# A vision transformer layer in float32: narrow layer norm statistics, 1/deviation in the rotation tables, rotation from PSUM, and one half's attention ahead of the other's

## The chip, the core and the metric

The kernel runs on one core of a Trainium2 chip. The metric is the device time of one execution in microseconds (us), the median of several runs.

## What is computed

One tower layer over 16 images of 96x96, cut to what matters here. A patch embedding makes 37 tokens of 256 features per image (592 tokens); then causal attention with 16 heads of 16, rotary positions and relative position terms on keys and values; then a mixture of 32 experts with two shared ones.

```python
def _layernorm(x, axis=-1, eps=1e-05):
    m = jnp.mean(x, axis=axis, keepdims=True)
    v = jnp.var(x, axis=axis, keepdims=True)
    return (x - m) / jnp.sqrt(v + eps)
...
q = _apply_rotary_interleave(shape(x @ w_q.T), cos, sin)   # k the same; v = shape(x @ w_v.T)
q = q / sqrt(DIM_PER_HEAD)
scores = jnp.einsum('bhqd,bhkd->bhqk', q, k)
scores = scores + jnp.einsum('bhqd,qkd->bhqk', q, rel)
scores = jnp.where(causal[None, None], scores, NEG_INF)
attn = jax.nn.softmax(scores, axis=-1)
ctx = jnp.einsum('bhqk,bhkd->bhqd', attn, v)
ctx = ctx + jnp.einsum('bhqk,qkd->bhqd', attn, rel)
out = ctx.transpose(0, 2, 1, 3).reshape(B, L, MODEL_DIM) @ w_o.T
...
h = _L0_tok_ref(x, ...)                      # patches @ W.T + b, class token, + positions
h = h + _L0_attn_ref(_layernorm(h, axis=-1), ...)
h = h + _L0_ffn_ref(_layernorm(h, axis=-1), ...)   # router, top 8 of 32 experts, 2 shared
```

## The kernel before

Features lie on partitions (256 = two tiles of 128, index m or s) and tokens on columns. The 592 tokens are worked on in two halves of 8 images, 296 columns (TH); t or g names the half.
Stages, each once per half:
- embed: 12 matmuls (six input chunks em by two tiles), then VectorE adds bias and positions into hT (L605).
- Layer norm k (0 before attention, 1 before the experts): mean (L300) multiplies hT with a full 128x128 matrix of 1/256, so each partition gets the mean of each token. centre (L592) subtracts into dT; ScalarE squares (L917) into xn; variance (L307) is again the full matrix; root (L921) and deviation (L598, a reciprocal on VectorE) work on 128 partitions by 296 columns, all partitions alike.
- Queries and keys: query_key (L315) on dT, and divide (L625) multiplies what is in PSUM by rs into qk. GpSimd multiplies by the cosine (L1126), VectorE swaps neighbours (shuffle, L631) and multiplies by the sine (L636), rotated (L644, L646) adds; queries are spread out by head parity, even on VectorE (L652), odd on ScalarE (L935). GpSimd also makes xn = dT * rs (L1134), from which values (L403) are computed, 111 tokens at a time; ScalarE copies them (L973, L977) and SP moves them by DMA into ve, three copies of 37 rows per half (L261).
- Scores (L377) in three rounds of two half rounds; VectorE (L662) and ScalarE (L948) copy each out. turn (L391) transposes ten query rows at a time into a window; ScalarE copies the relative part (L960), VectorE adds, takes the maximum and subtracts (softmax_top, L676 to L684), ScalarE takes the exponential (L968), VectorE sums and inverts (softmax_bottom, L690, L695), GpSimd writes probabilities (L1152). flip (L420) transposes back four rows at a time, ten flips a half, even ones copied by ScalarE (L981), odd ones by VectorE (L700).
- context (L436), copied and combined by ScalarE (L987) and VectorE (L706); project (L447); residual (L715).
- Norm 1, normalise (L719), a split of xn and of the weights into a high and a low fp32r part, the router (logits L515, sigmoid L1071 on ScalarE, then a chain of small VectorE operations to L855), and the expert matmuls gate_up (L495) and down (L506), first by hand and then in a loop over a ring of four weight slots, until the end.

The two halves are interleaved closely: the second half's queries are prepared while the first half's scores run, its scores run inside the first half's softmax, its softmax inside the first half's flips, and the first half's context comes only after the second half's windows have all been turned. Input DMAs go out on two queues (SP and ScalarE's), each in the order of its code; the constants cs are the first on ScalarE's.

## Time and profile before

| | |
|---|---|
| median of 3 runs | 283.97 us (282.7 to 284.74) |
| the profiled execution | 284.17 us, its span 282.1 us |
| TensorE busy | 258.4 us (92%) |
| VectorE, ScalarE, GpSimd busy | 155.8, 117.6, 91.5 us |
| mean granted clock of TensorE | 0.946 |
| DMA | 28.75 MB, mean 102 GB/s |

All times below are from one profiled execution, in us from the start of its span. PE is TensorE's matmuls, PEld its weight loads, DVE VectorE, ACT ScalarE, POOL GpSimd, SP the sync engine that issues DMAs. In the windows a clock of 1.00 is 2.4 GHz and 0.50 is 1.2 GHz, and a DMA share of 1 means all 16 DMA engines busy. In a timeline, brackets hold how long the engine stood idle before the row and who released it; xN is the number of records merged in a row.

### The profile page before, as it was taken

To read this page: it belongs to the slowest core of one execution; us is meant where nothing else is said; L and a number is where in the kernel's file an instruction comes from. 1 tells how busy PE (TensorE), PEld (TensorE's weight loads), DVE (VectorE), ACT (ScalarE), POOL (GpSimd) and SP (SyncE) were. 2 spreads that over 40 slices of the span, in tenths; PEclk is the share of its full clock that TensorE was granted. 3 is DMA by queue.
4 is the path that set the end of the run, shared out by engine and by line. 5 is a ranking of instruction groups with operands and counts; after the bars stand their busy time and mean duration, and the time that the engine had idled before them with its cause. 6 is when DMAs were issued, how large, how long until landed. Compare 5 with 4: busy or idle time off the path is not lost.

```text
span 282.1 us, 6261 instructions
## 1 busy us (share of the span) xinstructions
PE 258.4 (92%) x2100; PEld 237.3 (84%) x2100; DVE 155.8 (55%) x334; ACT 117.6 (42%) x242; POOL 91.5 (32%) x106
## 2 busy tenths in 40 slices
PE   8996879879599699789999999999999999999994
PEld 6774557757477389769999999999999999999994
DVE  1259295846644748857545455454545455464634
ACT  2010252615455447136445454544445454544430
POOL 4105050232512614136333333333333333333331
PEclk9998886959779979799999999999999999999999
DMA  7940000000021000007846353454635454552002
GB/s 261 361 166 24 27 23 2 19 25 14 25 68 58 0 2 0 1 13 290 245 107 171 122 148 148 132 165 122 172 105 167 126 147 149 132 164 69 17 3 86
DMA packets 13606, 28.75 MB, mean 102 GB/s; under 512 B 1367, under 2 KB 3831, under 8 KB 13591
## 3 DMA queue, kind: packets, MB, share of 16 engines
q1 hardware_dynamic: 11990, 26.39, 30.8%
q10 hardware_dynamic: 1601, 2.16, 2.2%
q8 instruction: 10, 0.16, 0.2%
q14 instruction: 5, 0.04, 0.1%
HBM read 27.26 MB, written 0.68 MB: 99 GB/s over the span
## 4 chain that ended last, share of the span: by engine, by line
PE 79%; DVE 13%; ACT 4%; issue 2%; POOL 1%; DVEq 0%; POOLq 0%
PE ps L495 39%; PE ps L506 19%; PE ps L329 4%; PE ps L403 3%; PE ps L315 3%; PE ps L436 2%; PE ps L420 2%; DVE turned L662 2%; PE ps L391 2%; PE ps L307 1%; DVE rs L598 1%; PE ps L323 1%; PE ps L300 1%; DVE st_mx L682 1%; DVE sc L676 1%
## 5 line engine op out<-in xcount | busy, mean ns | idle before, releaser
L1178 POOL TENSOR_TENSOR ac<-gu,cb 128x296 f32<-128x296 f32 x68 | 58.2, 857 | 112.3 <-DVE gu L792 107.6
L495 PE MATMUL ps<-xhi,whi 128*128 128x296 f32 x272 | 82.7, 304 | 1.8 <-DVE gu L792 1.7
L495 PE MATMUL ps<-xlo,whi 128*128 128x296 f32 x272 | 82.4, 303 | 0.0
L495 PE MATMUL ps<-xhi,wlo 128*128 128x296 f32 x272 | 82.1, 302 | 0.0
L792 DVE TENSOR_TENSOR gu<-sg,ps 128x296 f32<-128x296 f32 x68 | 31.1, 460 | 48.8 <-ACT sg L1056 45.5
L495 PEld LDWEIGHTS ps<-xhi,whi 128*128 128x128 f32 x272 | 52.3, 192 | 3.2 <-issue 3.1
L495 PEld LDWEIGHTS ps<-xlo,whi 128*128 128x128 f32 x272 | 52.5, 193 | 0.1
L495 PEld LDWEIGHTS ps<-xhi,wlo 128*128 128x128 f32 x272 | 52.2, 192 | 0.0
L1056 ACT ACTIVATE sg<-ps 128x296 f32<-128x296 f32 x68 | 28.2, 417 | 56.7 <-PE ps L495 55.7
L732 DVE TENSOR_TENSOR wlo<-wst,whi 128x768 fp32r<-128x768 f32 x30 | 29.4, 978 | 25.3 <-ACT whi L1000 25.3
L506 PE MATMUL ps<-ahi,whi 128*128 128x296 f32 x136 | 40.8, 300 | 1.2 <-POOL alo L1187 1.1
L506 PE MATMUL ps<-alo,whi 128*128 128x296 f32 x136 | 40.7, 299 | 0.0
L506 PE MATMUL ps<-ahi,wlo 128*128 128x296 f32 x136 | 40.4, 297 | 0.0
L1000 ACT CAST whi<-wst 128x768 fp32r<-128x768 f32 x34 | 28.3, 836 | 25.1 <-PE ps L506 25.1
L1062 ACT CAST ahi<-ac 128x296 fp32r<-128x296 f32 x68 | 29.3, 432 | 6.9 <-POOL ac L1178 6.9
L799 DVE TENSOR_TENSOR alo<-ac,ahi 128x296 fp32r<-128x296 f32 x64 | 30.6, 480 | 0.3 <-ACT ahi L1062 0.2
L506 PEld LDWEIGHTS ps<-ahi,whi 128*128 128x128 f32 x136 | 25.6, 188 | 1.6 <-ACT ahi L1062 1.3
L506 PEld LDWEIGHTS ps<-alo,whi 128*128 128x128 f32 x136 | 25.7, 189 | 0.0
L506 PEld LDWEIGHTS ps<-ahi,wlo 128*128 128x128 f32 x136 | 25.6, 188 | 0.0
L1152 POOL TENSOR_TENSOR yb<-sc,st_inv 128x100 f32<-128x100 f32 (+3 forms) x16 | 8.5, 551 | 26.5 <-DVE st_inv L695 24.9
L420 PE MATMUL ps<-cs,yb 128*74 128x128 f32 x74 | 11.5, 295 | 3.6 <-DVE turned L700 2.9
L420 PEld LDWEIGHTS ps<-cs,yb 128*74 128x74 f32 x74 | 8.1, 124 | 6.8 <-DVE turned L700 4.3
(100 smaller groups left out, 284.3 us busy)
## 6 DMA issues: line engine op xcount, KB each, us to landing
wst<-wexp SPq DMA_DIRECT2D x34, 384.0 KB, 4.0
cb<-combine SPq DMA_DIRECT2D x31, 296.0 KB, 3.7
wat<-wattn SPq DMA_DIRECT2D x4, 256.0 KB, 8.5
em<-emb SPq DMA_DIRECT2D x3, 272.0 KB, 4.5
em<-emb ACTq DMA_DIRECT2D x3, 272.0 KB, 6.2
ve<-rel_v ACTq DMA_DIRECT2D x1, 592.0 KB
out<-oT SPq DMA_DIRECT2D x2, 296.0 KB, 2.4
ve<-vt SPq DMA_DIRECT2D x4, 111.0 KB
```

The source lines that it names most:

```text
L329: mm = nc.tensor.matmul(ps[:, 4 + 2 * t + m, 0:TP], em[:, c, m * 128:(m + 1) * 128], em[:, c, D + t * TP:D + (t + 1) * TP], start=(c == 0) ...
L420: mm = nc.tensor.transpose(ps[0:PAIR, FLIP_BANKS[g][n % 2], (q % FQ) * 128:(q % FQ + 1) * 128], yb[:, q, 0:PAIR], ident)
L495: mm = nc.tensor.matmul(ps[:, 2 * pair + mat, 0:TH], w[:, slot, a:a + 128], x[:, m, half(t)], start=(k == 0), stop=(k == 3 * MC - 1))
L506: mm = nc.tensor.matmul(ps[:, 4 + 2 * t + m, 0:TH], w[:, slot, a:a + 128], x[:, r, :], start=(start and k == 0), stop=(stop and k == 2), s ...
L732: nc.vector.tensor_tensor(wlo[:, slot, :], wst[:, slot, :], whi[:, slot, :].bitcast(F32), ALU.subtract).then_inc(wlo_ready, 1)
L792: nc.vector.tensor_tensor(gu[:, r, :], sg[:, pair, :], ps[:, 2 * pair + 1, 0:TH], ALU.mult).then_inc(gu_ready, 1)
L799: nc.vector.tensor_tensor(alo[:, r, :], ac[:, r, :], ahi[:, r, :].bitcast(F32), ALU.subtract).then_inc(alo_ready, 1)
L1000: nc.scalar.copy(whi[:, slot, :], wst[:, slot, :]).then_inc(whi_ready, 1)
L1056: nc.scalar.activation(sg[:, pair, :], ps[:, 2 * pair, 0:TH], ACT.Silu).then_inc(silu_ready, 1)
L1062: nc.scalar.copy(ahi[:, r, :], ac[:, r, :]).then_inc(ahi_ready, 1)
L1152: nc.gpsimd.tensor_tensor(to, sc[:, c % 2, a:WIN, 0:keys(c)], st_inv[:, c % 2, a:WIN].unsqueeze(2).broadcast_to([128, WIN - a, keys(c)]), ...
L1178: nc.gpsimd.tensor_tensor(ac[:, r, :], gu[:, r if place is None else place, :], cb[:, slot, half(t)], ALU.mult).then_inc(act_ready, 1)
```

## The change

Nothing in the expert loop is touched. What is:
- Statistics: variance uses 32 columns of the averaging matrix and four quarters of a half, each 74 tokens, written to the four 32-partition strips of one PSUM bank. So sd and rs are 128 partitions by 74 columns, strip j holding quarter j. spread_rs brings 1/deviation back to all partitions by four matmuls with a broadcast column of the identity, and in norm 0 a fifth small one makes rst, 1/deviation with tokens on partitions.
- 1/deviation is multiplied into the cosine and sine tables (tables, two operations of 296 columns) instead of into queries and keys; query_key's PSUM is read directly by shuffle and by the cosine product, now both on VectorE and one matrix at a time; the sine product moves to GpSimd. Values are computed from dT, 74 tokens at a time (16 records a half before the copy, not 12), and ScalarE's copy scales them by rst (four copies a half). GpSimd's xn product is gone from norm 0.
- Value DMAs: four per half, rows 0 to 31 and 32 to 36 of each image of a pair. Both halves' value copies are in ahead of context(0).
- Input DMAs: the constants go behind three embedding chunks on ScalarE's queue, the key weights ahead of the second half's chunks on SP's.
- Order: the second half's queries and keys are prepared inside the first half's softmax, its scores inside the first half's flips, and the first half's context and projection come inside the second half's softmax. Six flips of a half go to ScalarE and four to VectorE.

```diff
 def variance(k, t):
     pe.wait_ge(sq_ready, 2 * k + t + 1)
     for m in range(MC):
-        mm = nc.tensor.matmul(ps[:, bank, 0:TH], mean_w, xn[:, m, half(t)],
-                              start=(m == 0), stop=(m == MC - 1))
+        for j in range(NQ):
+            a = t * TH + j * PAIR
+            mm = nc.tensor.matmul(ps[32 * j:32 * (j + 1), VAR_BANKS[2 * k + t], 0:PAIR], mean_w[:, 0:32],
+                                  xn[:, m, a:a + PAIR], start=(m == 0), stop=(m == MC - 1),
+                                  skip_group_check=True)
...
+def spread_rs(k, t):
+    pe.wait_ge(rs_ready, 2 * k + t + 1)
+    if k == 0:
+        nc.tensor.matmul(ps[0:PAIR, RS_BANKS[t], RST:RST + NQ], rs[:, :], ident[:, 0:128:32],
+                         start=True, stop=True).then_inc(rst_done, 1)
+    for j in range(NQ):
+        bank = RS_BANKS[2 * k + t] + j // 2
+        a = RS + (j % 2) * PAIR
+        mm = nc.tensor.matmul(ps[:, bank, a:a + PAIR], ident[:, 32 * j:32 * j + 1].broadcast_to([128, 128]),
+                              rs[:, :], start=True, stop=True)
+    mm.then_inc(rsb_done, 1)
...
-nc.vector.tensor_tensor(qk[:, mat, :, :], ps[:, QK_BANKS[t][mat]:QK_BANKS[t][mat] + 2, 0:TH],
-                        rs[:, half(t)].unsqueeze(1).broadcast_to([128, MC, TH]),
-                        ALU.mult).then_inc(qk_ready, 1)
...
+def shuffle(t, mat):
+    dve.wait_ge(qk_done, 2 * t + mat + 1)
+    if t:
+        dve.wait_ge((qrot_ready, krot_ready)[mat], t)
+    bank = QK_BANKS[t][mat]
+    nc.vector.stream_shuffle(qksw[:, mat, :, :], ps[:, bank:bank + 2, 0:TH], swap).then_inc(shuf_ready, 1)
+
+def cosine(t, mat):
+    dve.wait_ge(table_ready, 2 * t + 1)
+    bank = QK_BANKS[t][mat]
+    nc.vector.tensor_tensor(qkc[:, mat, :, :], ps[:, bank:bank + 2, 0:TH],
+                            cosr[:, :].unsqueeze(1).broadcast_to([128, MC, TH]),
+                            ALU.mult).then_inc(cos_ready, 1)
...
+def sine(t, mat):
+    pool.wait_ge(shuf_ready, 2 * t + mat + 1)
+    pool.wait_ge(table_ready, 2 * t + 2)
+    nc.gpsimd.tensor_tensor(qksw[:, mat, :, :], qksw[:, mat, :, :],
+                            sinr[:, :].unsqueeze(1).broadcast_to([128, MC, TH]),
+                            ALU.mult).then_inc(sin_ready, 1)
...
 for g in range(2):
-    sp.wait_ge(v_copied, 2 * (g + 1))
-    for r in range(NV):
-        n = (HB - r + NV - 1) // NV
-        sp.dma_start(ve[0:L, g * HB + r:(g + 1) * HB:NV, :],
-                     vt[r * L:(r + 1) * L, g * NV:g * NV + n, :]).then_inc(v_moved[g], 16)
+    sp.wait_ge(v_copied, NV * (g + 1))
+    for r in range(2):
+        for a, b in ((0, 32), (32, L)):
+            sp.dma_start(ve[a:b, g * HB + r:(g + 1) * HB:2, :],
+                         vt[r * L + a:r * L + b, g * NV:(g + 1) * NV, :]).then_inc(v_moved[g], 16)
...
-act.dma_start(cs[:, :], cst).then_inc(cst_in, 16)
 for c in range(1, KP, 2):
     act.dma_start(em[:, c, 0:D + TP], emb[c][:, 0:D + TP]).then_inc(em_in[c], 16)
+act.dma_start(cs[:, :], cst).then_inc(cst_in, 16)
```

Three places of the new order. On VectorE, from centring the first half (dT) to its last rotated operand, before:

```order
L592 TENSOR_TENSOR dT<-hT,ps 128x2x296
L598 RECIPROCAL rs<-sd 128x296
L625 TENSOR_TENSOR qk<-ps,rs 128x592 x2
L631 STREAM_SHUFFLE qksw<-qk 128x1184
L605 SCALAR_TENSOR_TENSOR hT<-ps,cs 128x8x36 x2
L636 TENSOR_TENSOR qksw<-qksw,cs 128x1184
L592 TENSOR_TENSOR dT<-hT,ps 128x2x296
L644 TENSOR_TENSOR qrot<-qksw,qkc 128x592
L646 TENSOR_TENSOR ke<-qksw,qkc 128x2x8x37
L652 TENSOR_SCALAR q2<-qrot,cs 128x592
```

and now:

```order
L649 TENSOR_TENSOR dT<-hT,ps 128x2x296
L657 RECIPROCAL rs<-sd 128x74
L692 STREAM_SHUFFLE qksw<-ps 128x592
L681 TENSOR_TENSOR cosr<-ps,cs 128x296
L681 TENSOR_TENSOR sinr<-ps,cs 128x296
L697 TENSOR_TENSOR qkc<-ps,cosr 128x592
L692 STREAM_SHUFFLE qksw<-ps 128x592
L697 TENSOR_TENSOR qkc<-ps,cosr 128x592
L707 TENSOR_TENSOR qrot<-qksw,qkc 128x592
L719 TENSOR_SCALAR q2<-qrot,cs 128x592
L712 TENSOR_TENSOR ke<-qksw,qkc 128x2x8x37
```

The second half's embedding (hT) went from the middle of the first half's rotation to behind it, the sine product is gone from VectorE, and tables and cosine products have come.

On TensorE, the second half's first windows (L391 on turned1, L420 in the changed kernel) and the first half's context (ve by turned0), before:

```order
L391 MATMUL ps<-cs,turned1 128x74 x10
L403 MATMUL ps<-wat,xn 111x256 x4
L403 MATMUL ps<-wat,xn 74x256 x2
L420 MATMUL ps<-cs,yb 74x128 x8
L391 MATMUL ps<-cs,turned1 128x74 x10
L420 MATMUL ps<-cs,yb 74x128 x12
L391 MATMUL ps<-cs,turned1 128x74 x10
L420 MATMUL ps<-cs,yb 74x128 x8
L391 MATMUL ps<-cs,turned1 128x74 x10
L420 MATMUL ps<-cs,yb 74x128 x9
L436 MATMUL ps<-turned0,ve 32x74 x64
```

and now:

```order
L455 MATMUL ps<-cs,yb 74x128 x8
L436 MATMUL ps<-wat,dT 74x256 x16
L455 MATMUL ps<-cs,yb 74x128 x8
L408 MATMUL ps<-q2,ke 74x74 x24
L455 MATMUL ps<-cs,yb 74x128 x12
L408 MATMUL ps<-q2,ke 74x74 x24
L455 MATMUL ps<-cs,yb 74x128 x9
L408 MATMUL ps<-q2,ke 74x74 x16
L474 MATMUL ps<-turned0,ve 32x74 x32
L420 MATMUL ps<-cs,turned1 128x74 x20
L474 MATMUL ps<-turned0,ve 32x74 x32
```

Before, all values, turns and flips of both halves stood ahead of the first context; now the values stand together, the second half's scores stand among the first half's flips, and the first context is split around the second half's turns.

On TensorE, from the second half's flips to the last mean, before:

```order
L420 MATMUL ps<-cs,yb 74x128 x16
L447 MATMUL ps<-ctxT,wat 128x296 x4
L420 MATMUL ps<-cs,yb 74x128 x21
L300 MATMUL ps<-hT,cs 128x296 x2
L436 MATMUL ps<-turned1,ve 32x74 x64
L307 MATMUL ps<-xn,cs 128x296 x2
L447 MATMUL ps<-ctxT,wat 128x296 x4
L300 MATMUL ps<-hT,cs 128x296 x2
```

and now:

```order
L420 MATMUL ps<-cs,turned1 128x74 x10
L455 MATMUL ps<-cs,yb 74x128 x8
L329 MATMUL ps<-xn,cs 32x74 x8
L455 MATMUL ps<-cs,yb 74x128 x12
L342 MATMUL ps<-rs,cs 128x74 x4
L455 MATMUL ps<-cs,yb 74x128 x17
L474 MATMUL ps<-turned1,ve 32x74 x64
L485 MATMUL ps<-ctxT,wat 128x296 x4
L320 MATMUL ps<-hT,cs 128x296 x2
```

The variance of the first half is now eight narrow matmuls among the flips, its spreading four more, and nothing but the projection stands between the last context and the last mean.

## Rows read from the trace of the kernel before

**Rows 1.** Page: busy tenths of TensorE, and its granted clock, in 40 slices
```profile
PE   8996879879599699789999999999999999999994
...
PEclk9998886959779979799999999999999999999999
```

**Rows 2.** Windows: length, PE, PEld, DVE, ACT, POOL busy (count), clock, DMA share, GB/s
```profile
5.20:6.20 1.00, 1.00 (x3) 0.67 (x2) 0.02 (x1) 1.00 (x1) 1.00 (x2) 1.00 0.98 381
...
8.20:9.20 1.00, 1.00 (x6) 0.78 (x5) 0.00 (x0) 0.00 (x0) 0.21 (x1) 1.00 0.98 320
...
58.30:64.00 5.70, 5.64 (x21) 4.33 (x22) 1.35 (x5) 0.83 (x2) 1.93 (x3) 0.50 0.07 24
...
75.20:79.00 3.80, 3.80 (x124) 3.80 (x128) 0.53 (x1) 0.64 (x2) 3.11 (x3) 0.50 0.09 28
...
124.60:282.00 157.40, 153.76 (x1126) 152.81 (x1126) 82.14 (x159) 72.04 (x156) 54.67 (x64) 1.00 0.45 134
```

**Rows 3.** Chain that ended last: start us, length us, engine, written tile, line
```profile
59.82 4.92 PE ps L403 x12
...
75.20 4.17 PE ps L436 x128
...
93.63 2.01 DVE rs L598
...
99.23 3.06 PE ps L495 x12
```

**Rows 4.** Timeline, head: start, length, engine, line, operation, idle before and releaser
```profile
6.37 0.20 ACT L926 ACTIVATE warm<-cs 128x1 f32<-128x1 f32 x1
...
13.52 0.77 DVE L592 TENSOR_TENSOR dT<-hT,ps 128x592 f32<-128x592 f32 x1 [1.45 <-PE ps L300]
...
16.46 0.51 ACT L921 ACTIVATE sd<-ps,cs 128x296 f32<-128x296 f32 x1 [1.43 <-PE ps L307]
...
17.00 2.00 DVE L598 RECIPROCAL rs<-sd 128x296 f32<-128x296 f32 x1 [2.71 <-ACT sd L921]
...
23.75 1.44 POOL L1134 TENSOR_TENSOR xn<-dT,rs 128x592 f32<-128x592 f32 x1
...
23.79 2.65 DVE L636 TENSOR_TENSOR qksw<-qksw,cs 128x1184 f32<-128x1184 f32 x1
...
33.31 1.62 PE L377 MATMUL ps<-q,ke 32*74 32x74 f32 x48 [1.40 <-ACT q L935]
...
42.09 1.38 DVE L636 TENSOR_TENSOR qksw<-qksw,cs 128x1184 f32<-128x1184 f32 x1
```

**Rows 5.** Timeline, attention, and last one group of the page's kind (ScalarE's flip copies)
```profile
45.32 0.25 DVE L676 TENSOR_TENSOR sc<-ps,zb 128x100 f32<-128x100 f32 x1
...
51.00 0.86 PE L391 MATMUL ps<-cs,turned 74*128 74x74 f32 x10
...
51.24 0.22 DVE L695 RECIPROCAL st_inv<-st_sum 128x10 f32<-128x10 f32 x1
...
58.36 1.47 PE L391 MATMUL ps<-cs,turned 74*128 74x74 f32 x10 [2.14 <-DVE turned L662]
...
58.98 1.45 POOL L1152 TENSOR_TENSOR yb<-sc,st_inv 128x333 f32<-128x333 f32 x2 [0.20 <-DVE st_inv L695]
...
74.25 0.30 PE L420 MATMUL ps<-cs,yb 128*74 128x128 f32 x1 [1.97 <-DVE turned L700]
...
88.94 2.92 PE L436 MATMUL ps<-turned,ve 74*32 74x74 f32 x128
...
97.63 1.55 PE L300 MATMUL ps<-hT,cs 128*128 128x296 f32 x4 [2.31 <-DVE hT L715]
...
L981 ACT COPY turned<-ps 74x512 f32<-74x512 f32 x10 | 5.8, 576 | 3.4 <-PE ps L420 3.2
```

**Rows 6.** Timeline of ScalarE: the sigmoid of the router
```profile
108.03 0.38 ACT L1071 ACTIVATE g_s<-ps 74x256 f32<-74x256 f32 x1
```

**Rows 7.** DMA issues: tiles, queue, count, size, median us to landing
```profile
combine<-cT SPq DMA_DIRECT2D x1, 74.0 KB, 1.7
```

More of the change, by code:

```diff
@@ L50 @@
 NF = -(-L // FQ)
-NV = 3
-HR = NV * L
+FLIP_DVE = (3, 5, 7, 9)
+FLIP_ACT = tuple(n for n in range(NF) if n not in FLIP_DVE)
+NV = HB // 2
+NQ = 4
+RS = 300
+RST = 500
 WARM_UP, TAIL_FILL = 4, 4
@@ L751, in _ @@
-            softmax_bottom(0, 0)
-            score_copy(1, 0)
-            softmax_bottom(0, 1)
-            softmax_top(0, 2)
-            score_copy(1, 1)
-            softmax_top(0, 3)
-            softmax_bottom(0, 2)
-            score_copy(1, 2)
-            softmax_bottom(0, 3)
+            embed(0)
+            centre(0, 0)
+            deviation(0, 0)
+            shuffle(0, 0)
+            tables(0)
+            cosine(0, 0)
+            shuffle(0, 1)
+            cosine(0, 1)
+            rotated_queries(0)
@@ new lines, in _ @@
+            spread_even(0)
+            rotated_keys(0)
+            embed(1)
+            score_copy(0, 0, 0)
+            score_copy(0, 0, 1)
+            centre(0, 1)
+            for r in range(1, NR):
+                score_copy(0, r, 0)
+                score_copy(0, r, 1)
+            deviation(0, 1)
+            softmax_top(0, 0)
+            shuffle(1, 0)
+            tables(1)
+            softmax_top(0, 1)
+            cosine(1, 0)
+            softmax_bottom(0, 0)
+            softmax_top(0, 2)
@@ new lines, in _ @@
+            shuffle(1, 1)
+            softmax_bottom(0, 1)
+            cosine(1, 1)
+            softmax_top(0, 3)
+            rotated_queries(1)
+            softmax_bottom(0, 2)
+            spread_even(1)
+            softmax_bottom(0, 3)
+            rotated_keys(1)
+            flip_copy(0, 3)
+            score_copy(1, 0, 0)
+            score_copy(1, 0, 1)
+            flip_copy(0, 5)
+            score_copy(1, 1, 0)
+            score_copy(1, 1, 1)
+            flip_copy(0, 7)
+            flip_copy(0, 9)
@@ new lines, in _ @@
+            score_copy(0, 0, 1)
+            score_copy(0, 1, 0)
+            squares(0, 1)
+            score_copy(0, 1, 1)
+            score_copy(0, 2, 0)
+            score_copy(0, 2, 1)
+            root(0, 1)
+            distance_scores(0, 0)
+            load_table(1, ACT.Exp)
+            distance_scores(0, 1)
+            copy_rst(1)
+            exponent(0, 0)
+            distance_scores(0, 2)
+            exponent(0, 1)
+            distance_scores(0, 3)
+            exponent(0, 2)
@@ L1154, in probabilities @@
                                             ALU.mult).then_inc(prob_ready, 1)
-            for g in range(2):
-                for c in range(NWIN):
-                    probabilities(g, c)
+            probabilities(0, 0)
+            sine(1, 0)
+            probabilities(0, 1)
+            sine(1, 1)
+            probabilities(0, 2)
+            probabilities(0, 3)
+            for c in range(NWIN):
+                probabilities(1, c)
             for n in range(RING):
```

442 lines of the change are left out of this document (219 added, 223 removed).

## The prediction

> **What bounds the kernel now.** I read the busy slices first [rows 1]: TensorE is at 9 in every slice from the 17th on, that is from about 120 us, while before it stands between 4 and 9 with a clock row that dips. The windows say the same in two figures [rows 2]: from 124.6 us to the end TensorE is busy 153.76 of 157.4 us at full clock, and this expert loop is not touched by the change. So the loop is a block of fixed length, and all that can move is when it starts. Next I read the chain of waits up to the router [rows 3]: it goes through the values (4.92 us for 12 records, 0.42 each), context (4.17 us for 128 records), the reciprocal of the deviation (2.01 us) and the first gate matmuls (3.06 us for 12 records), and hangs on the second mean, which starts at 97.63 us [rows 5]. It hands over from engine to engine all the way; none is full. Last, the timelines say what starts when [rows 4, 5].
>
> The sum is made against the profiled execution: span 282.1 us, 284.17 us in all, so 2.1 us lie around the span; the median shown is 283.97, 0.2 below. After the sigmoid of the router ends at 108.41 [rows 6], everything (router on VectorE, its stall, the loop) is the old code in the old order: 282.1 - 108.4 = 173.7 us that I carry over. I lay out the new order from the first mean to that sigmoid.
>
> **Durations that are not in the trace.** The reciprocal goes from 296 columns (2.00 us) to 74; the row with 10 columns takes 0.22 [rows 4, 5], so on a line between them it is 0.62. The root goes from 0.51 us to about 0.27 (0.20 for one column, 0.51 for 296 [rows 4]). Variance: 8 matmuls of 32 output rows by 74 columns. Nearest are the context matmuls, same shape, 128 records in 2.92 us [rows 5], two records per matmul: 0.045 us each, 0.4 us for eight; the upper bound is the old 1.0 us. Spreading 1/deviation: four matmuls with 128 weight columns and 74 moving ones, and a small one ahead in the first norm. A turn has 128 weight columns and 74 moving ones too, ten records in 0.86 us at full clock [rows 5]; two records per matmul would be 0.17 us, and four with the small one 0.7 us (0.5, if loads hide, to 1.2). The Trainium skill (TensorE: Matmul & The Clock Gate, LDWEIGHTS (loading the stationary operand)) says a weight load costs its columns divided by 1.2 in ns, whatever the moving side, which speaks against narrow matmuls; by it two passes of 128 columns are an estimated 0.21 us per spread matmul, 0.9 to 1.1 us a norm, and the sum would be about 0.3 us longer per norm. Values: two records of 256 columns per matmul; 0.42 us at the half clock of that stretch [rows 2, 3], so 0.21 at full, and 16 records a half in place of 12: 3.4 us instead of 2.6.
>
> **Head.** The query and key matmuls no longer feed a multiplication by 1/deviation; they are shuffled straight from PSUM. Before, dT is ready at 14.29; the reciprocal ends at 19.0, then come two multiplications, a shuffle, the other half's embedding, and the sine product, which took 2.65 us where its second run takes 1.38 [rows 4]. After: half of the queries to 15.5, variance 15.9, root 16.2, reciprocal 16.9, the other query half 16.9, spread 17.6, tables (two of 0.46) 18.5, cosine product 19.3, key shuffle 19.6 to 20.4, key cosine 21.2. GpSimd has the sine products at 1.44 us each [rows 4]: 18.6 to 20.0 and 20.5 to 21.95. The sum of queries follows: 0.76 us, then even spread 0.52 and keys 0.76, so 24.0. TensorE has finished the second embedding at 23.65. First scores at 24.0 against 33.31 [rows 4]: 9.3 us.
> The slow sine product lay beside GpSimd's xn product, which ended at 25.19, and 25.19 + 1.38 = 26.57 is nearly its end of 26.44: VectorE waited for GpSimd. The same would hold the query sum from 21.2 to 21.95, which is in my 24.0; without it 23.3. The Trainium skill (Advanced Engine Details and Errata, VectorE Performance Modes) says the second SBUF port is shared with GpSimd, so the two block each other; by it no other entry changes, as the new shuffles and cosine products read PSUM.
>
> **First half's attention.** Scores follow, and among them the second half's mean (1.0), queries (2.0) and variance (0.4); the second embedding's additions delay the mean to 25.5. TensorE reaches the first turn at 31.6, VectorE the first softmax at 32.8, against 45.32 [rows 5]: 12.5 us. On VectorE the first half's softmax, with its old durations, is now threaded with the second half's two shuffles, tables and two cosine products, about 4.0 us. Two real stalls: TensorE waits 0.6 us for the second tables (35.2), and the third softmax top waits for GpSimd's first probabilities until 38.3. Last probabilities end at 48.0 against 60.43 [rows 5]: 12.4 us.
> TensorE: flips 0 and 1 to 40.0, values of both halves 6.8 us to 46.8, flips to 48.05, second scores at 48.4 (rotated keys wait for GpSimd, 47.3 to 48.8), then scores and flips alternating, each waiting up to 0.6 us for a copy by ScalarE or VectorE (0.58 us for a flip's [rows 5]), ending at 57.1. ScalarE has eight value copies in the place of four; they delay the copies of the second scores, which is in the 57.1.
>
> **Context and second half.** Context(0) now stands ahead of turn(1, 0): 57.1 to 58.55. Turn(1, 0) follows at 58.55, where before it began at 58.36: none of the 12 us has come back yet, but half of context(0) is done, which before began at 75.20 [rows 3], and projection(0) ends at 64.85. From here the second half has little beside it. Top(1, 2) at 65.3, top(1, 3) 68.2 to 69.9; ScalarE's first flip copy stands behind the last exponent at 70.4, so TensorE idles 1.7 us, and once more 1.6 us while ScalarE loads the root's table, copies and takes the root. Deviation 73.95, spread, then flips paced by copies; flips end at 78.4, context(1) 79.3 to 82.2 against 91.85 [rows 5]. Copies, projection(1) to 85.4, residual, and the mean at 85.9 against 97.63 [rows 5]: 11.7 us. Ahead of the old one VectorE had the 2.01 us reciprocal, the normalising and both residuals in a file; the first two are now done before.
> To the sigmoid: gate_up(0) 1.6 us (12 records at full clock; before 3.06 [rows 3], after TensorE had stood 2.31 us [rows 5]), variance, gate_up(1), spread, logits, two idle matmuls, logits: sigmoid ends 94.5 against 108.41: **13.9 us**.
>
> **Three more terms.** (a) The constants' DMA moves behind three embedding chunks. TensorE has 3 records in the microsecond from 5.2 us where it has 6 in that from 8.2 [rows 2], so it waited for chunks; I give 0.5 us (0 to 0.8). The constants are needed at 10.3 at the latest; with six chunks and two weight matrices 2.4 MB precede their end, which at 381 GB/s is before 8 us. (b) The value copies into ve go by 32 and 5 rows rather than 37. In the trace their time shows a DMA share of 0.07, one of 16 engines, at 24 GB/s [rows 2]; 296 KB take 12 us, covered before. The 32-row combine write, 74 KB, lands in 1.7 us [rows 7]. So after 47.8 they land by about 52, ahead of 57.1. (c) Clock. My layout has every TensorE term at full clock. Before, stands of 2.14, 1.97 and 2.31 us [rows 5] were each followed by half clock, 0.50 from 58.3 to 64 and from 75.2 to 79 [rows 2]. The new order has fewer, but the two at 69.3 and 72.3 us look alike; context(1) would pay 4.17 - 2.92 = 1.25 us [rows 3, 5]. Values at half clock, as both times before, would pay up to 3.4. I take 2.0 (0 to 6).
>
> **Sum.** 94.5 - 0.5 + 173.7 = 267.7; 2.1 around the span make 269.8; 2.0 of clock make 271.8. I say 272.
>
> **Rivals.**
> Clock (15%): values and second flips both run at half clock, and softmax waits add to it: 4 to 6 us more than 269.8 plus some slip, 276.5. For it: values did so twice [rows 2]. Against: TensorE is closer packed from 38 to 68 us.
> DMA (5%): if the 32-row pieces still run at 24 GB/s, 12.3 us from 48.5 land at 61; context(0) is ahead of turn(1, 0), so 3.7 us of stand and a half clock after it: 278. Against: the combine row [rows 7]. The Trainium skill (DMA: Bandwidth & Descriptors, Why a DMA increments its semaphore by 16 and not by 1) says a copy uses the largest number up to 16 that divides its outer size, 16 for 32 and 1 for 37; by that the trace agrees at 37.
> Better (10%): no half clock and no port wait, 268.
> No effect (4%): attention is faster but the loop waits for something else at its start, weights or combine rows: 282. The loop's first weights are loaded at the kernel's start and the next ones asked for by the engines that are now earlier too, so little speaks for it.
> Slower (3%): TensorE at half clock from 38 to 86 us throughout. Its 39.7 us of terms (flips 12.2, values 6.8, contexts 5.8, scores 4.4, turns 3.4, the rest 7.1) grow by about 1.45 (context 4.17 to 2.92) and more for turns (1.47 to 0.86 [rows 5]) and values, 24 us less the 7 us of gaps that they fill: 287. It decides from some 15 us lost on, seven losses of 2 us; before shows two such stretches in that stage, 5.7 and 3.8 us long [rows 2].
>
> **How the numbers follow.** Likeliest 272 (63%), with its own range 269 to 275. The range of 268 to 278 leaves out about 15%. What a measurement can tell here is about 1%, 2.8 us: faster by over that is under 281: 93%; within 4%; slower 3%.
>
> **What would show it.** First scores near 23.5 us, first softmax top near 32.3, turn(1, 0) at 58 (no gain there), context(0) ahead of it, second mean near 85.5 to 87.5, the sigmoid near 94 to 96, and a loop of the old 157 us. A wait of context(0) on a DMA, a clock of half in the values, or a sine product over 1.5 us would show my terms wrong; the whole forecast is wrong if the second mean stands later than 95.

## The result, and the profile after

The changed kernel takes 273.6 us (median of 4 runs, 272.4 to 275.31), the kernel before 284.18 beside it: a ratio of 0.964 with a 95% interval of 0.957 to 0.971, so 10.6 us or 3.6% faster. Forecast were 272.0 with a range of 268 to 278. The profiled execution took 275.31 us with a span of 272.9, the slowest of the four; the other three had spans of 270.3 to 271.4 at a slightly higher granted clock (0.987 against 0.975). Of the six runs each of e5_wide and e10_divide below, one is fast (277.21 and 277.54 us) and five are slow, over 1.5% longer at a lower clock, so their medians are not comparable with the changed kernel's.

The page's slices of the changed kernel, TensorE's busy tenths and its granted clock [rows 1]:

```profile
PE   8999989998588997899999999999999999999994
...
PEclk9999999999777997999999999999999999999999
```

The first ten slices are now at 8 or 9 tenths, at full clock. What is left of the dips is one hole at the 11th slice (about 68 to 75 us), a clock of 7 in it and in the two slices behind it, and one more dip at the 16th.

Windows (length; busy time of PE, PEld, DVE, ACT, POOL; clock; DMA share; GB/s) [rows 2]:

```profile
41.00:48.50 7.50, 7.50 (x40) 5.20 (x39) 6.80 (x16) 3.47 (x8) 3.97 (x7) 1.00 0.04 13
...
68.50:72.00 3.50, 1.10 (x21) 0.64 (x20) 2.93 (x7) 2.23 (x5) 1.02 (x3) 0.91 0.00 0
72.00:78.00 6.00, 5.25 (x26) 4.43 (x25) 2.03 (x4) 2.82 (x6) 1.85 (x3) 0.50 0.01 3
...
115.50:272.90 157.40, 153.70 (x1126) 152.76 (x1126) 82.14 (x159) 71.97 (x156) 54.64 (x64) 1.00 0.45 134
```

The values (41 to 48.5) now run at full clock. TensorE works 1.1 of 3.5 us from 68.5 on and has half clock for the six us behind that. The last row is the same length of loop as in [rows 2], busy 153.70 against 153.76 us: it did not change, it only starts earlier.

The head on VectorE and GpSimd (start, length, engine, line, operation) [rows 4]:

```profile
13.93 0.77 DVE L649 TENSOR_TENSOR dT<-hT,ps 128x592 f32<-128x592 f32 x1 [1.75 <-PE ps L320]
16.84 0.62 DVE L657 RECIPROCAL rs<-sd 128x74 f32<-128x74 f32 x1 [2.14 <-ACT sd L1005]
...
21.55 0.76 DVE L697 TENSOR_TENSOR qkc<-ps,cosr 128x592 f32<-128x592 f32 x1
22.23 1.58 DVE L707 TENSOR_TENSOR qrot<-qksw,qkc 128x592 f32<-128x592 f32 x1
...
34.45 0.26 DVE L743 TENSOR_TENSOR sc<-ps,zb 128x100 f32<-128x100 f32 x1
```

```profile
21.74 1.44 POOL L1223 TENSOR_TENSOR qksw<-qksw,sinr 128x592 f32<-128x592 f32 x1 [0.52 <-DVE qksw L692]
```

The reciprocal takes 0.62 in place of 2.00. The query sum takes 1.58 where the same operation takes 0.77 later on (at 45.49, with GpSimd idle): it ends 0.63 behind GpSimd's sine product. First softmax at 34.45, against 45.32 [rows 5].

TensorE, from the spread to the first scores, and then the second half of the batch [rows 4, 5]:

```profile
15.95 0.47 PE L329 MATMUL ps<-xn,cs 128*32 128x74 f32 x16
...
17.51 0.29 PE L337 MATMUL ps<-cs,rs 128*74 128x4 f32 x2
17.66 1.09 PE L342 MATMUL ps<-rs,cs 128*128 128x74 f32 x8
18.59 2.21 PE L350 MATMUL ps<-dT,wat 128*128 128x296 f32 x8
...
25.16 1.02 PE L408 MATMUL ps<-q,ke 32*74 32x74 f32 x30 [0.49 <-DVE ke L712]
```

```profile
58.99 1.50 PE L420 MATMUL ps<-cs,turned 74*128 74x74 f32 x20
...
71.64 1.93 PE L455 MATMUL ps<-cs,yb 128*74 128x128 f32 x8 [1.79 <-ACT turned L1064]
74.32 1.07 PE L455 MATMUL ps<-cs,yb 128*74 128x128 f32 x4 [0.75 <-ACT turned L1064]
75.18 1.82 PE L342 MATMUL ps<-rs,cs 128*128 128x74 f32 x8
...
85.11 3.88 PE L485 MATMUL ps<-ctxT,wat 128*128 128x296 f32 x8 [1.20 <-DVE ctxT L773]
89.64 1.24 PE L320 MATMUL ps<-hT,cs 128*128 128x296 f32 x4 [0.65 <-DVE hT L782]
```

A stand is a time in which TensorE has nothing to do. Turn(1, 0) starts at 58.99, no earlier than before (58.36). The two stands before the flips are there, and the eight transposes of two flips take 1.93 us (1.04 to 1.07 elsewhere in this trace) and projection(1) 3.88, both at half clock. The second mean starts at 89.64 against 97.63, and the router's sigmoid ends at 99.03 against 108.41. From there to the end it is 173.9 us (173.7 before).

Why TensorE stands at 70 us is in ScalarE's rows: the flip copies wait for the last exponent, and the next one for the table load.

```profile
70.61 0.51 ACT L1051 ACTIVATE sc<-sc 128x370 f32<-128x370 f32 x1 [1.27 <-DVE sc L751]
71.02 1.05 ACT L1064 COPY turned<-ps 74x512 f32<-74x512 f32 x2
72.09 1.28 ACT L1015 ACT_TABLE_LOAD   x1
```

### The profile page after: what moved, and what is told of

It reads as the page before. It is cut to its first block, busy times and chain, and to the rows that moved or that the text cites. A ratio compares the mean times of both kernels' runs of the same rounds, so it can differ in the third digit from the quotient of the medians.

```text
span 272.9 us, 6479 instructions
## 1 busy us (share of the span) xinstructions
PE 255.2 (94%) x2192; PEld 234.6 (86%) x2192; DVE 147.9 (54%) x338; ACT 118.1 (43%) x250; POOL 89.5 (33%) x106
## 3 DMA queue, kind: packets, MB, share of 16 engines
q10 hardware_dynamic: 1601, 2.16, 2.4%
## 4 chain that ended last, share of the span: by engine, by line
PE 75%; DVE 9%; issue 9%; POOL 3%; ACT 2%; DVEq 0%; POOLq 0%
PE ps L553 39%; PE ps L564 19%; PE ps L365 3%; PE ps L350 2%; POOL yb L1241 2%; PE ps L359 2%; PE ps L408 2%; PE ps L485 1%; PE ps L320 1%; PE ps L342 1%; PE ps L474 1%; PE ps L455 1%; PE ps L573 1%; DVE st_mx L749 1%; DVE sc L743 1%
## 5 line engine op out<-in xcount | busy, mean ns | idle before, releaser
L1154 ACT ACTIVATE sg<-ps 128x296 f32<-128x296 f32 x68 | 28.2, 418 | 56.5 <-PE ps L553 55.5
L553 PEld LDWEIGHTS ps<-xlo,whi 128*128 128x128 f32 x272 | 51.9, 191 | 0.1
L1241 POOL TENSOR_TENSOR yb<-sc,st_inv 128x100 f32<-128x100 f32 (+3 forms) x16 | 9.1, 593 | 38.8 <-DVE st_inv L762 38.8
L455 PE MATMUL ps<-cs,yb 128*74 128x128 f32 x74 | 12.4, 312 | 4.4 <-ACT turned L1064 3.7
L455 PEld LDWEIGHTS ps<-cs,yb 128*74 128x74 f32 x74 | 8.8, 134 | 7.1 <-ACT turned L1064 5.0
## 6 DMA issues: line engine op xcount, KB each, us to landing
em<-emb ACTq DMA_DIRECT2D x3, 272.0 KB, 4.6
em<-emb SPq DMA_DIRECT2D x3, 272.0 KB, 4.8
```

What stands on the lines that cost most here:

```text
L455: mm = nc.tensor.transpose(ps[0:PAIR, FLIP_BANKS[g][n % 2], (q % FQ) * 128:(q % FQ + 1) * 128], yb[:, q, 0:PAIR], ident)
L553: mm = nc.tensor.matmul(ps[:, 2 * pair + mat, 0:TH], w[:, slot, a:a + 128], x[:, m, half(t)], start=(k == 0), stop=(k == 3 * MC - 1))
L1154: nc.scalar.activation(sg[:, pair, :], ps[:, 2 * pair, 0:TH], ACT.Silu).then_inc(silu_ready, 1)
L1241: nc.gpsimd.tensor_tensor(to, sc[:, c % 2, a:WIN, 0:keys(c)], st_inv[:, c % 2, a:WIN].unsqueeze(2).broadcast_to([128, WIN - a, keys(c)]), ...
```

## The experiments

The theory: the gain has three parts that start the loop earlier (narrow statistics, folding 1/deviation into the tables, the first half's work ahead of the second's), and TensorE's stands cost twice, once as idle time and once as half clock behind them. The rival for each: it does nothing, or what it does is hidden. Medians are of 4 runs (e2, e3) or 6; the kernel before had medians of 283.12 to 284.05 beside them. The variants ran on four different chips, so where two of them are compared the ratios to the kernel before are given too. keep_clock(n, bank) issues n matmuls into a free PSUM bank that nobody reads, the idle matmuls of the text.

**Order of the input transfers, as before.**

```diff
+            act.dma_start(cs[:, :], cst)      # ahead of the embedding chunks again
...
-            act.dma_start(cs[:, :], cst)
```

> The changed kernel with the input DMAs in their old order (constants first on ScalarE's queue, key weights behind the second half's chunks). My prediction had the new order gain 0.5 us; the trace of after has the first mean at 12.73 against 12.33 before, so it may lose 0.4. If the prediction's term holds: first mean at 12.8 or later and the time 0.5 us longer than the changed kernel's. If the new order loses by holding the second half's first chunk back: first mean at about 12.3, TensorE's embedding group about 0.4 us shorter, time 0.3 to 0.5 us shorter (within what five rounds can tell, so the trace decides).

275.08 us, ratio 0.972 (0.967 to 0.978), overlapping the changed kernel's. The first mean started at 12.61 us, and at 12.73 in the changed kernel. In the traces of the other variants, whose input order is the changed kernel's, it starts between 12.21 and 12.72, and with the old order it also started at 12.33 and at 11.98 (the kernel before and e11_before_fill). The reordering gave nothing that can be measured, neither the 0.5 us of gain nor the 0.4 of loss.

**The value copies as 37 rows.**

```diff
-                    for a, b in ((0, 32), (32, L)):
-                        sp.dma_start(ve[a:b, ...], vt[r * L + a:r * L + b, ...])
+                    sp.dma_start(ve[0:L, ...], vt[r * L:(r + 1) * L, ...])
```

> The changed kernel, but each copy of the value operand between the partitions is one transfer of 37 rows again, as before, in place of one of 32 rows and one of 5. Theory (the third extra term of the sum): a copy of 37 rows goes through one DMA engine at 24 GB/s, 296 KB then need 12.3 us from about 49.1, so they land at about 61 to 64; context(0) starts at 57.5 in the changed kernel without waiting for them and would now wait 4 to 6 us; the median would be 277 to 280. Rival: the transfers of the separate copies lie beside each other and land before 57.5; the median stays at 273.6, within 1.

286.81 us, ratio 1.010 (1.005 to 1.016): slower than the kernel before. Context(0) in this kernel's timeline of TensorE, and a window:

```profile
64.87 2.20 PE L473 MATMUL ps<-turned,ve 74*32 74x74 f32 x64 [7.76 <-DMA ve<-vt]
...
73.09 3.78 PE L484 MATMUL ps<-ctxT,wat 128*128 128x296 f32 x8
```

```profile
58.00:72.00 14.00, 7.13 (x150) 6.60 (x151) 1.31 (x4) 0.82 (x3) 0.00 (x0) 0.54 0.07 23
```

The transfers go at 23 GB/s, and context(0) waits 7.76 us for the first half's. I had expected 4 to 6, and a median of 277 to 280. The waits do not end there: TensorE's clock is 0.54 over 14 us, turn(1, 0) is 8.0 us late, projection(0) 9.9, the second mean 11.5. The change brings its gain only with the split copies: without them the DMA that the old order covered stands in front of everything. The Trainium skill (DMA: Bandwidth & Descriptors, Why a DMA increments its semaphore by 16 and not by 1) gives a copy the largest number of engines up to 16 that divides its outer size, so one for 37 and 16 for 32. By that, the trace agrees for the 37 rows (a share of 0.07, one of 16), and the split copies use more than one (0.39 on average from 49 to 57 us, 0.60 at most in a stretch of 2 us).

**The first half's context behind the second half's turns.**

```diff
-            context(0, 0)
             turn(1, 0)
             turn(1, 1)
-            context(0, 1)
             turn(1, 2)
-            project(0, 4)
-            pe.wait_ge(h2_ready, MC)
-            mean(1, 0)
             turn(1, 3)
+            context(0, 0)
+            context(0, 1)
...
```

> The changed kernel, but context, projection and the first mean of the following norm of the first half are issued on TensorE behind the second half's turns, where they stood in the kernel before; the narrow statistics, the tables and the rotation from PSUM stay. Theory: the order of the halves is worth 3 to 5 us in this kernel, since the waits for the second half's roots and flips come back with nothing in them; the second mean of norm 1 at 93 to 95 in place of 89.6, the median 277 to 279. Rival: the early work only moves waits, and what is gained comes from the head alone; the second mean within 1 us of 89.6, the median at 273.6.

(VectorE's and ScalarE's parts of that work and some flips move with it.) 277.74 us, ratio 0.977 (0.970 to 0.984): by the medians 4.1 us worse than the changed kernel, within the theory's 3 to 5, though the two intervals just touch and its fastest run, 274.21, lies among the changed kernel's. The place is not quite the one expected. The second mean is only 2.1 us later (91.76); the turns and context(0) ran at half clock instead:

```profile
58.24 4.03 PE L420 MATMUL ps<-cs,turned 74*128 74x74 f32 x40 [0.69 <-DVE turned L729]
62.20 4.18 PE L474 MATMUL ps<-turned,ve 74*32 74x74 f32 x128
```

against 1.55 + 1.55 us for the same 128 records in the changed kernel. The longest stand of the 18 us ahead of this half clock is 0.69 us, so a long stand did not bring it on, and no run has this order with the waits filled. How much of the 4.1 us is the order and how much the clock is open.

**Idle matmuls in three waits of the second half.**

```diff
             variance(1, 0)
-            flip(1, 2, 5)
+            keep_clock(4, 5)
+            flip(1, 2, 4)
+            keep_clock(2, 5)
+            flip(1, 4, 5)
...
+            keep_clock(3, 5)
             project(1, 0)
```

> The changed kernel with nine idle matmuls of 0.43 us put where TensorE stands: four behind the second norm's variance of half 0, two ahead of the fifth flip, three ahead of the second projection. Theory (the half clock from 72 to 79 and from 85 to 89 us costs about 4 us in the profiled execution, and comes of TensorE's stands): clock 1.00 there, projection(1) 2.3 us instead of 3.9, second mean at 86 to 88 instead of 89.6, time 1.5 to 3.5 us shorter. Rival (that stretch is paced by ScalarE's copies, table load and root, so the clock there is worth nothing, and the fillers delay real work): the clock is up, but the second mean stays within 0.5 us of 89.6 or comes later.

270.9 us, ratio 0.960 (0.955 to 0.965), its runs (270.19 to 271.85) all below those of the changed kernel. The work between the waits is the same; projection(1) and the second mean:

```profile
83.43 2.16 PE L485 MATMUL ps<-ctxT,wat 128*128 128x296 f32 x8
86.24 1.24 PE L320 MATMUL ps<-hT,cs 128*128 128x296 f32 x4 [0.65 <-DVE hT L786]
```

2.16 instead of 3.88, and the mean 3.4 us earlier. With the clock held the changed kernel is 2.7 us faster. Up to 1.0 of this lies in the router's wait, where nothing was filled and the clock stayed full all the same (173.9 us from the sigmoid to the end in the changed kernel, 172.9 here).

**ScalarE's flip copies ahead of the last exponent.**

```diff
-            exponent(1, 3)
             flip_copy(1, 0)
             flip_copy(1, 1)
+            exponent(1, 3)
```

(and the same for the first half)

> The changed kernel with ScalarE's first two flip copies of each half ahead of the last exponent instead of behind it. Theory (ScalarE's order, not its load, makes TensorE stand 1.8 us at 69.8): flips 2 and 3 of the second half start at about 69.9 instead of 71.6, the stand is under 0.5 us, and the half clock after it goes; second mean 1 to 3 us earlier than 89.6. Rival (the next thing on ScalarE, table load and root, is late as before and takes the gap over): second mean within 0.5 us of 89.6.

271.88 us, ratio 0.966 (0.960 to 0.972). The first stand went, and a longer one came behind it, as the rival has it, where the copy waits for the table load and the root:

```profile
72.91 0.63 PE L455 MATMUL ps<-cs,yb 128*74 128x128 f32 x4 [2.39 <-ACT turned L1064]
...
74.23 3.83 PE L455 MATMUL ps<-cs,yb 128*74 128x128 f32 x17
...
82.78 2.26 PE L485 MATMUL ps<-ctxT,wat 128*128 128x296 f32 x8 [1.20 <-DVE ctxT L773]
```

Half clock followed it too, a granted clock of 0.60 from 74 to 76 us and of 0.54 from 76 to 78, but it ended with the flips. The second mean was at 85.69 all the same, as everything stood 2.3 us earlier by then and projection(1) ran at full clock, 2.26 us against 3.88. Ahead of that projection TensorE stands 1.2 us in both kernels. So whether a stand brings half clock is not decided by its length alone: in front of projection(1) the same 1.2 us were followed by half clock in the changed kernel and in e2_ve37 (3.88 and 3.95 us), and by full clock here, in e5_wide and in e10_divide (2.26 in all three).

**Wide statistics.** The root, the reciprocal and the variance over 296 columns on all partitions, without the spread matmuls.

```diff
-        sd = sb("sd", [128, PAIR])
-        rs = sb("rs", [128, PAIR])
+        sd = sb("sd", [128, TH])
+        rs = sb("rs", [128, TH])
...
```

> The changed kernel with the norm statistics wide again (variance by the full averaging matrix, root and reciprocal over 296 columns, no spreading matmuls; four small matmuls make 1/deviation by token). Theory: what counts is the first half's chain, reciprocal 2.00 instead of 0.62, variance 1.0 instead of 0.4, root 0.5 instead of 0.3, less about 0.9 for the spreading: first scores 1.0 to 1.5 us later than 25.16, and 1.5 to 2.5 us more in all. Rival (the spreading costs as much as the narrow work saves, and the rest is hidden): within 0.5 us of the changed kernel.

283.42 us (277.21 to 285.11): by the medians 9.8 us worse than the changed kernel, where I had expected 1.5 to 2.5. Its fastest run, 277.21 at a clock of 0.975, is 3.6 us worse; the other five had clocks of 0.939 to 0.957. The fastest run is the profiled one, and in it the first scores were 1.3 us later (26.45) and the second mean 2.5 us (92.18). So the next run filled the waits, to see what the wide statistics cost at an equal clock.

**Wide statistics with idle matmuls in the waits of the first 85 us.**

> The wide statistics of e5_wide (the layer norm spread and its root and reciprocal over all partitions), with idle matmuls into a free PSUM bank in TensorE's waits of the first 85 us, so that TensorE does not stand long. Theory: the narrow statistics are worth only about 1.5 to 2 us by their own operations and the other 8 us of e5_wide's median are granted clock lost behind longer waits; with the waits filled the clock is 0.98 or above and the median 273 to 277. Rival: the 10 us are the cost of the wide operations themselves, or of something that fillers do not touch; the median stays at 281 to 284.

(18 of them: eight around the two spreads of the first norm, seven among the second flips, three ahead of projection(1).) 275.19 us, ratio 0.971 (0.968 to 0.975), the clock 0.998 to 1.00 in all six: 2.0 us under e5_wide's fastest run and 8.2 under its median, and no run is left at a low clock. Beside e4_fill, the changed kernel with nine idle matmuls (270.9), the narrow statistics are worth 4.3 us where the clock is held; the ratios of the two, 0.971 and 0.960, make 3.2 us of it, so 3 to 4.

**No folding into the tables.** 1/deviation is copied to SBUF, queries and keys are multiplied by it there, and shuffle and cosine read the products.

```diff
-            shuffle(0, 0)
-            tables(0)
+            tables(0)                      # two copies of 1/deviation out of PSUM
+            shuffle(0, 0)                  # with qk = ps * rs ahead of it
...
-                nc.vector.tensor_tensor(qkc[:, mat, :, :], ps[:, bank:bank + 2, 0:TH], cosr ...)
+                nc.vector.tensor_tensor(qkc[:, mat, :, :], qk[:, mat, :, :], cs ...)
```

> The changed kernel without folding 1/deviation into the rotation tables: the spread 1/deviation is copied to SBUF (in two copies, in the place of the two table products), queries and keys are multiplied by it into SBUF one after the other, and shuffle and cosine product read them there, as before the change; the sine product takes the constant table. Narrow statistics, scaling of the values by token and the order of the halves stay. Theory: the shuffle is no longer hidden behind the statistics, two multiplications of 0.77 come in, and cosine products with both operands in SBUF wait for GpSimd: first scores 2.5 to 4 us later, at 27.7 to 29.2 in place of 25.16, and as much at the end: median 276 to 278. Rival: the head is bound by the statistics and the second embedding anyway, the first scores at under 26.2 and the median within 1 us of 273.6.

282.41 us (277.54 to 285.43), by the medians 8.8 us worse than the changed kernel, where I had expected 2.5 to 4; the fastest run, at a clock of 0.988, is 3.9 us worse. The first scores are only 1.5 us later than 25.16. TensorE, though, has run out of work ahead of them in the profiled run (281.84 us):

```profile
26.65 2.89 PE L409 MATMUL ps<-q,ke 32*74 32x74 f32 x48 [2.42 <-DVE ke L715]
29.47 2.34 PE L321 MATMUL ps<-hT,cs 128*128 128x296 f32 x4
```

```profile
26.60:32.00 5.40, 5.35 (x56) 4.15 (x58) 2.24 (x5) 1.28 (x2) 0.00 (x0) 0.50 0.07 24
```

A stand of 2.42 us, and 5.4 us at half clock: 48 records of scores take 2.89 us, 1.62 at full.

**The same with idle matmuls.**

```diff
+            pe.wait_ge(rst_ready, 1)
+            keep_clock(4, 1)
             scores(0, 0, 0)
```

(and the nine of e4_fill)

> The kernel of e10_divide (no folding of 1/deviation into the rotation tables) with idle matmuls: four in the 2.42 us that TensorE waits for the first rotated queries, and the nine of e4_fill; the 2.17 us wait ahead of flip(0, 0) stays empty, as every PSUM bank is in use there. Theory: folding is worth 4 to 5 us by its own work (first scores 1.5 us later, the second half's rotation in the way of the first softmax 3 us) and the rest of e10's 9 us over the changed kernel is half clock in the first scores and second flips; first scores at 26.7 with 1.62 in place of 2.89, second mean at 91 to 93, median 274 to 277. Rival: the 9 us are the additional VectorE work all through the first half, and fillers give back less than 2 us: median 280.5 to 282.

276.04 us, ratio 0.976 (0.972 to 0.979). First scores at full clock:

```profile
26.89 1.62 PE L409 MATMUL ps<-q,ke 32*74 32x74 f32 x48 [0.70 <-DVE ke L721]
```

That is 6.4 us under e10_divide's median and 1.5 under its fastest run. Beside e4_fill's 270.9, folding is worth 5.1 us where the clock is held, 4.4 by the ratios (0.976 and 0.960). The second mean is at 90.90, against 86.24 in e4_fill.

**The kernel before with its waits filled.**

```diff
             scores(1, 2)
+            keep_clock(3, 3)
             turn(1, 0)
...
+            keep_clock(3, 5)              # ahead of the last flip of the first half
...
             project(1, 0)
+            keep_clock(4, 5)
```

> The kernel before with idle matmuls in the three stands that came ahead of its half clock: three ahead of turn(1, 0) (2.14 us), three ahead of the last flip of the first half (1.97 us), four ahead of the second mean of norm 1 (2.31 us). Theory: part of what the change brought is clock (0.946 to 0.975 in the profiled runs); values(1) at 5.12 would go back to 2.6, context(0) from 4.17 to 2.9, the first gate matmuls from 3.06 to 1.6: the median 278.5 to 281. Rival: the lost clock lies beside waits for VectorE and ScalarE and costs the kernel before nothing; median within 1 us of 283.6.

277.7 us, ratio 0.979 (0.975 to 0.984): ten idle matmuls and no other change give the kernel before 6.4 us of its 284.05, more than expected. Values(1), after turn(1, 0):

```profile
57.43 2.79 PE L403 MATMUL ps<-wat,xn 128*111 128x256 f32 x12
```

against 5.12 in that kernel without them. Between kernels whose waits are filled (277.7 and 270.9) the change is worth 6.8 us, 5.4 by the ratios (0.979 and 0.960), and not 10.6. The filled kernel before still has a mean clock of 0.975 to 0.981: it is at 0.84 from 33 to 42 us and at 0.72 from 42 to 49, where its first values take 4.83 us, and at 0.87 from 100 to 110. So even the 6.8 hold some clock. The single figures are no shares of it: 4.3 for the narrow statistics and 5.1 for folding are more than the whole, as each was measured with the other in place.

**Candidates.** The first put together early copies, second flips ahead of the spread, and two fillings:

> A candidate for a better kernel: the changed kernel with ScalarE's first flip copies of each half ahead of the last exponent and of the table load behind it, the second half's flips on TensorE ahead of its spread, two idle matmuls ahead of projection(1) and four in the wait for the router's weights. Theory: the waits that carry the half clock are gone at both places; second mean of norm 1 at 84 to 86, sigmoid at 92.5 to 94.5, no half clock at 103 to 109, the median 267 to 269.5. Rival: the two repairs of e4_fill and e6_flips_early overlap and the router's half clock is paid elsewhere; the median 270.5 to 272.

(Two of VectorE's flip copies also move ahead of its deviation and its normalising.) 272.05 us, ratio 0.960 (0.957 to 0.964), the rival's figure; the second mean, expected at 84 to 86, stands at 89.12 in the profiled run (273.76 us). The half clock began at 74 us, 2 us behind a stand of 1.61 among the flips that nothing filled, long before the two idle matmuls ahead of projection(1); context(1) and they ran in it, with a clock of 0.58 from 72 to 85.

```profile
72.27 1.04 PE L455 MATMUL ps<-cs,yb 128*74 128x128 f32 x8 [1.61 <-POOL yb L1243]
...
79.03 4.17 PE L474 MATMUL ps<-turned,ve 74*32 74x74 f32 x128 [0.57 <-DVE turned L769]
83.14 2.08 PE L359 MATMUL ps<-idle 128*128 128x256 f32 x4
```

The second took the early copies of e6_flips_early, kept the changed kernel's order of flips on TensorE and filled the long wait:

```diff
             variance(1, 0)
-            flip(1, 2, 5)
+            flip(1, 2, 4)
+            keep_clock(4, 5)
+            flip(1, 4, 5)
...
+            keep_clock(3, 5)
             project(1, 0)
...
             down(1, 1, 1, 0)
+            keep_clock(4, 7)
```

> A candidate: the changed kernel with ScalarE's first two flip copies of each half ahead of the last exponent (as in e6_flips_early), four idle matmuls in the 2.39 us wait behind the second pair of flips, three ahead of projection(1), and four in the wait for the router's weights; flips and spread on TensorE stay in the changed kernel's order. Theory: e6's early copies and e4's filled waits add up where e8_all's other moves cost something: clock 1.00, second mean of norm 1 at 84.5 to 85.7, sigmoid ends at 94.0 to 95.0, the rest 172.8, the median 268.5 to 270. Rival: both repair the same wait, so no sum; the median 270.5 to 271.5, as e4_fill (270.9).

269.2 us, ratio 0.952 (0.947 to 0.957): the fastest of all, 4.4 us under the changed kernel, as much as e6_flips_early (1.7) and e4_fill (2.7) together. Its page:

```profile
PEclk9999999999999999999999999999999999999999
```

Four of six runs lie within 0.2 us, at a clock of 1.00; the other two, at 0.994 and 0.987, took 272.2 and 272.5.

## Why the prediction came out as it did

The sum was 269.8 us with every TensorE term at full clock, and 2.0 for clock. The nearest kernel that has no clock loss, e4_fill, takes 270.9, and the loss is 2.7. So the mechanism held, and each of the two parts came out about 1 us too small. That the first part is so near has some luck in it: in e4_fill's trace the second mean is 0.8 us and the sigmoid 1.6 us later than laid out, and the block behind it is 0.8 us shorter than the one carried over. The times of the layout are given below with the 0.5 us taken off that I gave the order of the input transfers.

- **The loop as a fixed block:** right. 173.7 us were carried over, 173.9 measured. With full clock behind the router's wait it is 172.9 (e4_fill), so the carried block itself held 0.8 us of clock loss.
- **Head:** first scores forecast at 23.5, measured 25.16. Reciprocal 0.62 and variance 0.47 (forecast 0.4) are as estimated, the root took 0.32 (0.27). Three terms missed. The DMA order gave nothing where I took 0.5 off. I had read it from 3 records against 6 in a microsecond [rows 2], but TensorE is busy 1.00 in both rows, and in the variants' traces, with the same embedding, the first of these microseconds holds 3 to 6 records: the count says nothing of a wait. The spread took 1.08 us (17.51 to 18.59) and not 0.7. The estimate of 0.9 to 1.1 by the Trainium skill (TensorE: Matmul & The Clock Gate, LDWEIGHTS (loading the stationary operand)) agrees with it; why a record of a spread takes 0.136 us and one of the turn that I scaled from 0.086 no run here shows. And the key shuffle came later than laid out (20.84, not 19.1), so that GpSimd's second sine product ended at 23.18 and not 21.45; the query sum waited for it, as foreseen, and ended at 23.81. The sentence of the Trainium skill that the prediction draws on for this wait (Advanced Engine Details and Errata, VectorE Performance Modes) is on VectorE instructions that use two ports; that it holds for this addition of two SBUF tiles was my reading of the kernel before, and the 1.58 us bear it out.
- **First half's attention:** first softmax 34.45 (32.3), last probabilities 50.24 (47.5): the head's lateness of 1.7 us grew to 2.2 and 2.7. Values at full clock in 7.07 us (6.8), ending 2.0 us late. The scores end at 57.5 (56.6), only 0.9 late: among the second scores and flips I had laid out more waiting than came (two waits, 0.56 and 0.63 us).
- **The value copies:** right that they matter, and e2_ve37 prices it: 13.2 us, twice what my DMA rival gave (6 us, 278). Wrong was the landing "by about 52": the traffic lasted to about 56.5, a mere 1 us ahead of context(0). The first one was issued at 49.14 and not at 47.8, and the row I took the rate from was one lone transfer; here eight follow one another, and their issuing alone takes SyncE's queue 6.20 us.
- **Turn(1, 0) with no gain:** right, 58.99 against a forecast of 58.05 and 58.36 before.
- **The two stands:** right in place and cause. The first is 1.79 us (1.7). The second is 0.75 and not 1.6, since the flips between the two ran at half clock and filled the rest; in e10_divide's trace, where they ran at full clock, it is 1.56.
- **Clock:** the step that was mis-sized. I named context(1) as what would pay (1.25 us); it ran at full clock in 2.93. The flips and the spread behind the stands paid, and projection(1), 3.88 instead of 2.16. The second mean was therefore at 89.64 and not at 85.4 in the profiled run, outside the 85.5 to 87.5 that I gave as a sign; with filled waits it is at 86.24. The sigmoid, at 99.03, is outside its 94 to 96 as well. Only in part by the clock: from the second mean to it I had laid out 8.6 us, and it took 9.4 in the changed kernel and in e4_fill, at full clock.
- **Rivals:** the clock rival (276.5) lay too high for this kernel, but its mechanism weighs as much as the single edits do: take one edit away and the median loses 8.8 to 9.8 us, where the fastest run loses 3.6 to 3.9 and a comparison at held clock 3 to 5. The better rival (268) asked for no half clock and no port wait; without half clock this kernel takes 270.9 (e4_fill), and no run took the port wait away. "Slower" came true in one variant only, e2_ve37: by the 37-row copies, and by the half clock behind the wait for them.

What I did not price is how much clock the kernel before gives away: 6.4 us, by e11_before_fill. A forecast that compares two kernels should price the clock in both.

## What to carry to other kernels

Where handovers between engines leave TensorE short waits, fill them first and measure then: here ten idle matmuls gave 2.1% in the old kernel and nine gave 1.0% in the new one, and with the clock held the comparison of two variants no longer hangs on which of their runs fell to a low clock. What an edit is worth is measured beside the others, and such figures do not add up. When a consumer is moved earlier, look up every transfer that its old place covered: the same change was 3.6% faster with copies split at 32 rows and 1.0% slower with copies of 37. An edit can be worth more at the end than at its place: two that moved the first scores by 1.3 and 1.5 us were worth 3 to 5 us at the end at held clock.

## What was not expected of the hardware

- Stands of TensorE of 1.6 to 2.4 us were followed by 3 us or more of half clock in several traces, but a stand of the same length at the same place could also pass without, as the two rows below show. In e3_context_late half clock set in at 60 us with no stand over 0.69 us in the 18 us ahead of it. And the same kernel (e5_wide) had a mean clock of 0.975 in one run and 0.939 in two others, 277.2 and 285 us. Nothing in the kernel differs between them. The router's wait, first in the changed kernel and then in e4_fill (a record of 0.45 us is at half clock, one of 0.30 at full):

```profile
105.45 0.55 PE L553 MATMUL ps<-xhi,whi 128*128 128x296 f32 x1 [1.74 <-DVE gu L875]
105.80 0.45 PE L553 MATMUL ps<-xlo,whi 128*128 128x296 f32 x1
```

```profile
102.08 0.38 PE L556 MATMUL ps<-xhi,whi 128*128 128x296 f32 x1 [1.76 <-DVE gu L879]
102.29 0.30 PE L556 MATMUL ps<-xlo,whi 128*128 128x296 f32 x1
```

- VectorE waited for GpSimd in an ordinary addition of two SBUF tiles in fp32: 1.58 us for the query sum beside GpSimd's product, 0.77 for the same operation without one. In e10_divide it took 1.91 us, and in both it ended 0.63 us behind the product. The key shuffle, which reads PSUM, began while GpSimd's first product ran and took 0.82, as without one (0.81). The cosine products tell nothing here: each began ahead of GpSimd's, and took 0.76 or 0.77 with its operand in PSUM and, in e10_divide, in SBUF. No run took the wait away by itself, so its price in the end is open.
- GpSimd's sine product took 1.44 us with a table of 296 columns repeated twice, and 1.78 us in e10_divide with the constant table of 37 columns repeated 16 times, for the same 592 elements.
- A table load on ScalarE took 1.28 us, with the next operation starting right behind it, and it stands in the chain to the second norm.
